# The limit of the maxima as a minimum over pairs, and the weights' exponents in rows of 17

### What is the reference?

```python
def layer(x, ctx, w_gate, w_up, w_down):
    x = x + mha(layernorm(x), ctx, ctx)      # scores masked to -10000 where key > query
    x = x + ffn(layernorm(x), w_gate, w_up, w_down)
    return x

def mx_linear(x, w):                         # used three times by ffn
    return einsum('bsh,oh->bso', q_act(x), q_w(w))

def quantize_mx(x, ...):                     # q_act and q_w: 32 neighbours share one scale
    amax  = max(abs(xb), axis=-1)            # xb: blocks of 32
    scale = exp2(clip(floor(log2(amax)) - emax_elem, -127, 127))
    return quantize_elem(xb / scale, ...) * scale
```

### Which lines change?

The tile `limit` (one number per partition) becomes `tops`, which holds, for every maximum, a pair: the negated maximum and the limit. The two maxima reductions write the first number of each pair; the limit itself is then a `tensor_reduce` with a minimum over each pair, where it was a `tensor_scalar` with a per-partition scalar in place. The tile `wpow` becomes three rows of 17 of which 16 are used, and the three operations that write or read it go over three rows of 16 instead of one of 48.

```diff
--- before.py
+++ after.py
@@ -171,7 +171,7 @@
             hT[:, TILES - SPARE - 3 + i, :].rearrange("p (j c) -> p j c", j=HG) for i in range(3))
         pick = sb("pick", [P, GROUPS], F32)
         picks = sb("picks", [P, GROUPS, P], F32)
-        limit = sb("limit", [P, 1], F32)
+        tops = sb("tops", [P, 2, HG, GROUPS, 2], F32)
         minus_half = sb("minus_half", [P, 2], F32)
 
         ctx = sb("ctx", [P, 2, D], F32)
@@ -205,7 +205,7 @@
         hq = sb("hq", [P, 2, D], BF16)
         wraw = sb("wraw", [P, KINDS, D], F32)
         wamax = sb("wamax", [P, KINDS * NB], F32)
-        wpow = sb("wpow", [P, KINDS * NB], I32)
+        wpow = sb("wpow", [P, KINDS, NB + 1], I32)
         winv = sb("winv", [P, KINDS * NB], I32)
         wfac = sb("wfac", [P, 2, KINDS * NB], BF16)
         wy = sb("wy", [P, KINDS, D], F32)
@@ -557,10 +557,11 @@
             nc.gpsimd.memset(future_s[:, :, :], 0.0).then_inc(consts_ready, 1)
             nc.gpsimd.memset(future_t[:, :, :], 0.0).then_inc(consts_ready, 1)
             nc.gpsimd.memset(masked_t[:, :, :], 0.0).then_inc(consts_ready, 1)
-            nc.gpsimd.memset(limit[:, :], -MASKED).then_inc(consts_ready, 1)
+            limits = tops.rearrange("p u r g t -> p (u r g t)")
+            nc.gpsimd.memset(limits, -MASKED).then_inc(consts_ready, 1)
             pool.wait_ge(consts_ready, 7)
-            nc.gpsimd.affine_select(out=limit[:, :], in_=limit[:, :], compare_op=ALU.is_ge,
-                                    fill=3e38, base=P - 2, pattern=[[0, 1]], channel_multiplier=-1
+            nc.gpsimd.affine_select(out=limits, in_=limits, compare_op=ALU.is_ge, fill=3e38, base=P - 2,
+                                    pattern=[[0, 2 * HEADS * 2]], channel_multiplier=-1
                                     ).then_inc(consts_ready, 1)
 
             def build_masks(n):
@@ -680,20 +681,21 @@
 
             def maxima(n):
                 u = n % 2
+                if n == 0:
+                    dve.wait_ge(consts_ready, 8)
                 dve.wait_ge(s_done, n + 1)
-                wait(dve, n_turned, n - 1)
+                wait(dve, nmax_ready, n - 1)
                 for half in range(2):
-                    nc.vector.tensor_reduce(nmax[:, u, half * 2:half * 2 + 2, 0:GROUPS],
+                    nc.vector.tensor_reduce(tops[:, u, half * 2:half * 2 + 2, :, 0],
                                             s_ps[:, half * 2:half * 2 + 2, :, :], AX, ALU.max,
                                             negate=True).then_inc(max_ready, 1)
 
             def limit_maxima(n):
                 u = n % 2
-                if n == 0:
-                    dve.wait_ge(consts_ready, CONSTS)
+                wait(dve, n_turned, n - 1)
                 dve.wait_ge(max_ready, n * 2 + 2)
-                nc.vector.tensor_scalar(nmax[:, u, :, 0:GROUPS], nmax[:, u, :, 0:GROUPS],
-                                        limit[:, 0:1], None, ALU.min).then_inc(nmax_ready, 1)
+                nc.vector.tensor_reduce(nmax[:, u, :, 0:GROUPS], tops[:, u, :, :, :], AX, ALU.min
+                                        ).then_inc(nmax_ready, 1)
 
             def reciprocals(n):
                 dve.wait_ge(pv_done, n * 2 + 2)
@@ -778,13 +780,15 @@
                 i = n // 2
                 wait(dve, wy_ready, i * KINDS)
                 dve.wait_ge(ws_steps, i * 4 + 1)
-                nc.vector.tensor_scalar(wpow[:, :], wamax[:, :].bitcast(I32), EXP_FIELD, None,
-                                        ALU.bitwise_and).then_inc(ws_steps, 1)
+                powers = wpow[:, :, 0:NB]
+                nc.vector.tensor_scalar(powers, wamax[:, :].rearrange("p (k b) -> p k b", k=KINDS).bitcast(I32),
+                                        EXP_FIELD, None, ALU.bitwise_and).then_inc(ws_steps, 1)
                 dve.wait_ge(ws_steps, i * 4 + 2)
-                nc.vector.tensor_scalar(winv[:, :], wpow[:, :], -1.0, INV_BITS, ALU.mult, ALU.add
+                nc.vector.tensor_scalar(winv[:, :].rearrange("p (k b) -> p k b", k=KINDS), powers, -1.0, INV_BITS, ALU.mult, ALU.add
                                         ).then_inc(ws_steps, 1)
                 wait(dve, wq_ready, i - 1)
-                nc.vector.tensor_scalar(wfac[:, i % 2, :], wpow[:, :].bitcast(F32), 16.0, None, ALU.mult
+                nc.vector.tensor_scalar(wfac[:, i % 2, :].rearrange("p (k b) -> p k b", k=KINDS),
+                                        powers.bitcast(F32), 16.0, None, ALU.mult
                                         ).then_inc(ws_steps, 1)
 
             def element_powers(n):
```

### What did one profiled run look like?

The page is one execution under the profiler, slowest core; times in us unless marked ns, Lnnn a source line. Parts: engine busy times, 40 slices in busy tenths (PEclk is TensorE's granted clock), DMA queues, the critical chain, the costliest instruction groups (busy, mean ns, idle before and its releaser), DMA issues. The chain is left out here.

```text
span 788.8 us, 22751 instructions
## 1 busy us (share of the span) xinstructions
PE 718.7 (91%) x8759; PEld 496.6 (63%) x8800; DVE 628.0 (80%) x1425; ACT 533.9 (68%) x886; POOL 444.3 (56%) x456
## 2 busy tenths in 40 slices
PE   1899999999899988989838999999999999999996
PEld 1788888888888877878813444444444444444443
DVE  2566888888978899798685888888888888888886
ACT  2354656657666675666576777777777777777775
POOL 6276777777867778777752444444444444444442
PEclk9899999979989997999858999999999999999999
DMA  5122223321323320221000000000000000000001
GB/s 176 42 81 81 91 91 96 96 67 59 95 69 96 96 88 23 69 69 56 2 0 1 15 27 23 18 29 27 25 18 28 27 27 15 28 28 28 14 28 41
DMA packets 20987, 39.27 MB, mean 50 GB/s; under 512 B 2320, under 2 KB 2448, under 8 KB 20880
## 3 DMA queue, kind: packets, MB, share of 16 engines
q1 hardware_dynamic: 20880, 37.82, 14.8%
HBM read 29.43 MB, written 8.39 MB: 48 GB/s over the span
## 5 line engine op out<-in xcount | busy, mean ns | idle before, releaser
L957 POOL TENSOR_TENSOR fz<-inter,finv 128x512 fp8e4<-128x512 f32 x128 | 151.6, 1185 | 213.6 <-DVE finv L1006 213.6
L939 ACT ACTIVATE fzb<-fz 128x512 bf16<-128x512 fp8e4 x128 | 144.2, 1126 | 0.0
L428 PE MATMUL o_ps<-vals,pT 128*128 128x33 f32 x1024 | 132.0, 286 | 2.9 <-issue 2.8
L428 PEld LDWEIGHTS o_ps<-vals,pT 128*128 128x128 f32 x1024 | 128.5, 204 | 7.6 <-issue 3.9
L971 DVE TENSOR_TENSOR inter<-sg,u_ps 128x512 f32<-128x512 f32 x128 | 88.0, 688 | 56.3 <-ACT sg L926 50.3
L895 PE MATMUL g_ps<-gateT,hT 128*128 128x512 bf16 x497 | 130.0, 381 | 2.3 <-PEq L165 1.3
L913 PE MATMUL y_ps<-downT,iT 128*128 128x512 bf16 x499 | 130.9, 382 | 0.8 <-issue 0.2
L895 PE MATMUL u_ps<-upT,hT 128*128 128x512 bf16 x499 | 130.1, 380 | 0.7
L946 ACT ACTIVATE iT<-t_ps 128x512 bf16<-128x512 bf16 x128 | 76.4, 597 | 77.9 <-PE t_ps L903 77.9
L686 DVE TENSOR_REDUCE nmax<-s_ps 128x8 f32<-128x1024 f32 x64 | 75.3, 1218 | 28.3 <-PE s_ps L381 28.3
L646 POOL TENSOR_TENSOR wy<-wM,wy 128x512 f32<-128x512 bf16 x48 | 54.6, 1166 | 73.0 <-DVE wM L806 73.0
(11 more groups left out here) (89 smaller groups left out, 1222.3 us busy)
## 6 DMA issues: line engine op xcount, KB each, us to landing
x<-x_dram SPq DMA_DIRECT2D x32, 256.0 KB, 2.7
ctx<-ctx_dram SPq DMA_DIRECT2D x32, 256.0 KB, 2.9
out_dram<-y SPq DMA_DIRECT2D x32, 256.0 KB, 2.0
wraw<-w_gate_dram SPq DMA_DIRECT2D x16, 256.0 KB, 3.4
wraw<-w_up_dram SPq DMA_DIRECT2D x16, 256.0 KB, 3.7
wraw<-w_down_dram SPq DMA_DIRECT2D x16, 256.0 KB, 4.4
ident<-identity_dram SPq DMA_DIRECT2D x1, 64.0 KB, 1.9
```

What stands on the lines that cost most here:

```text
L428: mm = nc.tensor.matmul(outputs[:, head // HO, head % HO, :], pT[:, (n * 2 + half) % HALVES, r, g, :], vals[:, u, head, :], start=True, st ...
L939: nc.scalar.activation(blocks_last(zb[:, s, :]), z8[:, c % 3, :].rearrange("p (b j) -> p j b", b=NB), ACT.Copy).then_inc(zb_ready, 1)
L957: nc.gpsimd.tensor_tensor(z8[:, c % 3, :].rearrange("p (b j) -> p b j", b=NB), inter[:, s, :].rearrange("p (b j) -> p b j", b=NB), inv[:, ...
```

### What were the times without the change?

| | |
|---|---|
| time, median of 3 runs | 789.29 us (788.51 to 791.38) |
| the profiled execution: time, span | 790.77 us, 788.8 us |
| busy over the span: PE, DVE, ACT, POOL | 718.7, 628.0, 533.9, 444.3 us |
| 60 to 220 us, 160 us: PE, DVE, ACT, POOL busy | 149.88, 137.73, 97.65, 120.66 us |
| 220 to 380 us, 160 us: PE, DVE, ACT, POOL busy | 147.13, 136.55, 104.48, 119.83 us |
| 380 to 788 us, 408 us: PE, DVE, ACT, POOL busy | 382.26, 324.87, 309.69, 172.64 us |

### Did it help?

Run time went down by 1.5%.

| | before | after |
|---|---|---|
| time, median of 4 runs each | 789.58 us (788.51 to 791.38) | 777.45 us (774.21 to 779.91) |
| ratio after / before | | 0.9848, 95% interval 0.9809 to 0.9888 |
| the profiled execution: time, span, mean clock of TensorE | 790.77 us, 788.8 us, 0.937 | 774.21 us, 772.4 us, 0.958 |
| first product of the feed-forward net starts at | 419.1 us | 401.0 us |

The account below looks back on a forecast made before the run. TensorE was taken to bound the attention phase, busy 297 of 320 us; of a ceiling of about 7 us of waits for scaled weights, about 4 us were counted as saved, giving 785.5 us, range 781 to 790.

Parts of the forecast that it names:

- the ceiling: Attention phase: the most to win is TensorE's wait for the scaled weights, 5.9 us in 320 us, about 7 us in all.
- The excess of the small operations: VectorE's limit, exponents and inverses (570, 472, 652 ns) wait for GpSimd; a minimum by reduction takes about 0.2 us.
- rows of 17: Weights' operations on VectorE: if freed by these rows, 0.29 and 0.47 us go per pair of tiles; less sure.
- About 1.1 us leaves the chain in a weight step: VectorE's chain of limit, weight maxima, factors, clamp and scaling gets about 1.1 us shorter in a weight step.
- the clamp needs GpSimd's last rounding: Weight step: this rounding ends at 255.74 us, the factors at 256.89, so only 1.1 us can be gained there.
- The slower rival: VectorE's minimum over pairs costs 1.2 us, adding some 20 us, a quarter reaching TensorE: about 794 us; slower by over 0.5%: 0.09.

Follow-up runs that it names:

- the limit alone: The kernel before with only the limit changed to a minimum over pairs, the weights' exponents still in one row of 48: 778.64 us, ratio 0.9892.
- the exponents alone: The kernel before with only the weights' exponents put in rows of 17, the limit still the old `tensor_scalar` in place: 784.35 us, ratio 0.9955.

### Why was the prediction wrong?

The direction and the operations were right; the size was not, since a whole term was missing.

- **The main cause of the measured gain is TensorE's clock.** In the profiled executions the same 6457 matmuls of the attention phase took 314.92 us instead of 331.45, at a granted clock of 0.96 instead of 0.91: 16.5 of the 18.1 us by which the feed-forward net starts earlier. TensorE ran at 1.2 GHz for some 64 us of that stretch before and for 27 us after. The kernel before, with nothing added but four idle matmuls per weight step in TensorE's gaps, got a clock of 0.98 and 7 us (778.71 us beside 785.87), with VectorE's waits still there. With these matmuls on both sides the change showed no gain clear of noise over whole executions (0.9894 and 0.9899 of the kernel before), though the profiled pair of them is 5.6 us apart in the attention phase.
- **The step that failed** is the ceiling. The prediction took all that the change could win to be TensorE's wait for the scaled weights, about 7 us in the phase, and counted on 4 of them. That wait fell by only 1.9 us in 300 (5.7 to 3.8), less than the forecast had it. The prediction costed the matmuls as fixed. They were not: the profile before had a granted clock of 0.92 from 60 to 380 us, so up to 8% of that stretch, some 26 us by estimate, hung on the clock, and the forecast put this term at nothing without a reason.
- **The excess of the small operations was waiting for GpSimd, and a reduction has none:** right. The limit took 186 ns as a minimum over pairs (predicted about 0.2 us), and rows of 17 freed exponents and inverses too (204 and 203 ns, from 472 and 652), which the prediction held for less sure.
- **About 1.1 us leaves the chain in a weight step** (limit, weight maxima, factors, clamp, scaling): right up to the factors, wrong at the end of the chain. Counted from the start of the tile's first maxima reduction, the factors were ready after 5.01 us instead of 5.98 on average, the scaled weights after 8.10 instead of 8.17. The waiting moved to the clamp, which went from 606 to 1227 ns, and the scaling behind it ended 0.78 to 0.80 us after a GpSimd multiplication in 15 of 16 steps, before the change and after it. The prediction saw that the clamp needs GpSimd's last rounding, but not that clamp and scaling would then wait inside for the next GpSimd operations.
- **The slower rival,** a minimum over pairs as costly as a big reduction, 1.2 us, did not come about: 186 ns. (It has 16 rows of two in a partition; the prediction said 32.)
- **What each part is worth:** the limit alone gave a ratio of 0.9892, the exponents alone 0.9955.

Open: whether the removed waits are what raised the clock is argued, not shown. Ahead of one long fall TensorE had been busy for 1.59 of 3.40 us, with 1.17 us of idle time for the scaled weights, and filling such stretches raises the clock; that the change works in the same way fits. Against it stand four things. Both runs meant to make the wait longer again (0.68 us of VectorE work added per weight step, 776.2 and 775.97 us) left it as it was, so that this direction was not tested. The clock fell about as often after the change as before, eight times and ten; what went were the long falls, of 10 us and more, and why some last 3.4 us and others 10 or 13.7 is not settled: with the limit alone two long ones followed waits of only 0.21 and 0.53 us. One of the long falls of the profile before, worth 5.6 of the 18.1 us, came ahead of any scaled weights, behind a wait that the kernel after has too. And the profiled pair lies far apart in clock (0.937 and 0.958). So part of what this pair shows is luck of timing; not all of the gain is, since all four kernels in which both operations are changed, with or without additions, had medians of 776 to 777.5 us, and the kernel before medians of 784.6 to 789.6.

Nor is the share of the clock 9 tenths beyond the profiled pair. At the same mean clock of 0.952 four executions of the kernel before took 782.8 to 785.8 us and three with the limit alone 777.2 to 778.2; at 0.956 and 0.958 two of the kernel before took 780.6 us, and six of the changed kernel, with or without added VectorE work, 774.2 to 776. This leaves some 5 to 7 us to shorter waits or to where in the kernel the clock was low.

### What carries over to other kernels?

Where the granted clock is below 1 in a stretch that TensorE bounds, price the clock before the waits: here it was worth more than the waits themselves, and a few idle matmuls in TensorE's gaps were a quick test of it. That a single wait decides whether the matmuls behind it run at half clock was not shown. A small VectorE operation that takes several times the duration of its like is worth a look at what GpSimd runs at its end; another form of it (a reduction, or rows that don't join) can pass, but the waiting may move to the next operation that can't. To shorten a chain, or to lengthen it as a test, look first whether an operation near its end waits inside for another engine, as the clamp and the scaling did here: it takes up the difference.

### What did the runs show of the hardware that was not expected?

- A `tensor_tensor` on VectorE, the scaling of the weights, waited for GpSimd too: in the kernel before, in the changed one and in the one with a reduction of 0.67 us between clamp and scaling, 15 of 16 scalings ended 0.77 to 0.80 us after a GpSimd multiplication did, whenever they started; the sixteenth, beside none, took 0.94 to 0.96 us. That is why the reduction cost nothing: the scaling behind it took 1.20 us instead of 1.68, and ended as long after the clamp as before.
- In the kernel before, the limit by `tensor_scalar`, on rows of 4 that lie 32 apart, waited for GpSimd (570 ns on average, up to 1101), so rows that are set apart do not by themselves keep an operation clear of it; three rows of 16 in a pitch of 17, read or written against 48 numbers in one run, did (204 ns). The Trainium skill, "Vector Engine (DVE) Microarchitecture Reference", 5.1, makes the two-port mode, the one that needs the shared ports, hang on the outermost dimension being even, or of the same size on both sides; 4 rows, and 3 rows against one run of 48, agree with that. The price of leaving that mode is small here: 204 ns instead of 187 at the least.
- The same program, the kernel before, took 783.32 us in one execution at a mean clock of 0.952 and 791.23 us in another at 0.937: differences of 1% between executions go along with the clock.
